# The second norm, its row scatters and the table weights, moved into the expert stage of a graph network block

### What does this kernel compute?

```python
x = x + _L0_gnn_ref(_layernorm(x), edge_index, edge_weight, ...)
x = x + _L0_ffn_ref(_layernorm(x)[None], ...)[0]                # 6 experts, top 2
x = x + _L1_gnn_ref(_layernorm(x), k, q, v and a linears, relation_att, relation_msg, ...)
x = x + _L1_ffn_ref(_layernorm(x)[None], ...)[0]
# in _L1_gnn_ref: a weight by type of node, then maps by relation
k, q, v = (_typed_matmul(h, W, node_type) for W in (k_linears, q_linears, v_linears))
q_att = jnp.einsum('nhd,rhde->rnhe', q, relation_att)
v_msg = jnp.einsum('nhd,rhde->rnhe', v, relation_msg)
```

### Which lines change?

Measuring, square root and scaling of the second norm go into `phase_experts`: for group c they run among the experts of group c + 1, for the last group behind its experts. The row scatters follow them there on GpSimd, behind those of the node numbers. The loops over groups of ScalarE and VectorE are unrolled. The weights of the tables, the relation maps and the list of node numbers are loaded in the expert stage, into buffers that outlive it. In `phase_tables` the first three loads of sorted rows are issued at once, the clearing of two row blocks of `q_dram` follows them, and ScalarE and VectorE wait for that clearing ahead of their first copies.

```diff
-def phase_experts(nc, s, xT, gate, weights):
+def phase_experts(nc, s, a, xT, gate, weights):
+        ROOT_AT = 5 * 2 * FH + 3
+        xn, std = sb("f_xn", [TP, NT, D]), sb("f_std", [TP, NT])
         @block.gpsimd
+            for t in range(NT):
+                pool.wait_ge(normed, t + 1)
+                pool.indirect_dma_start(out=s.xs_dram, out_offset=bass.IndirectOffsetOnAxis(ap=s.slot[:, t:t + 1], axis=0), in_=xn[:, t, :],
+                                        in_offset=None).then_inc(sent, 16)
             pool.wait_ge(named, 16 * NT)
+            pool.wait_ge(sent, 16 * NT)
         @block.sync
+            for n, name in enumerate(("q", "k", "v")):
+                for y in range(TYPES):
+                    sp.dma_start(s.wqkv[:, :, y, n * D:(n + 1) * D], a[f"L1_gnn_{name}_linears"][y].rearrange("(f p) n -> p f n", p=P)).then_inc(ahead, 16)
...
+            sp.wait_ge(named, 16 * NT)
+            sp.dma_start(s.node[:, :], s.node_dram.rearrange("(k p) o -> p (k o)", p=P), allow_slow_non_contiguous=True).then_inc(ahead, 16)
+            sp.wait_ge(ahead, 16 * (3 * TYPES + 3 * HEADS + 1))
         @block.scalar
+            def deviation(c):
+                group = slice(c * GT, (c + 1) * GT)
+                act.wait_ge(summed, (c + 1) * GT)
+                act.activation(std[:, group], s.mv[:, group, 1], ACT.Sqrt, bias=s.eps[0:TP, :]).then_inc(root, 1)
-            with act.Fori(0, NT // GT) as c:
+            for c in range(NG):
                 for n, (_, layer, e, m, q) in enumerate(hidden):
...
+                    if c and n == ROOT_AT:
+                        deviation(c - 1)
+            deviation(NG - 1)
         @block.vector
-            with dve.Fori(0, NT // GT) as c:
+            for c in range(NG):
                 for no, (_, e, k) in enumerate(outs):
...
+                    if c and no == GT - 1:
+                        measure(c - 1)
+                    if c and no == 2 * GT - 1:
+                        scale(c - 1)
+            dve.wait_ge(oa, NG * NO + OB)
+            measure(NG - 1)
+            scale(NG - 1)
 def phase_tables(nc, s, a, q_dram, kv_dram):
         @block.sync
-            (the loads of weights, maps and node numbers, now in phase_experts)
+            def draw(t):
+                sp.dma_start(x_rows[:, t % 3, :], s.xs_dram[t * P:(t + 1) * P, :]).then_inc(x_in[t % 3], 16)
+
+            for t in range(3):
+                draw(t)
             sp.wait_ge(z, 1)
             for n in range(2):
-                sp.dma_start(q_dram[N + n * TP:N + (n + 1) * TP, :], tab[0:TP, 0, 0, 0, :]).then_inc(w_in, 16)
-            sp.wait_ge(sorted_in, 16 * NT)
+                sp.dma_start(q_dram[N + n * TP:N + (n + 1) * TP, :], tab[0:TP, 0, 0, 0, :]).then_inc(cleared, 16)
         @block.gpsimd
-            (the 25 scatters of rows, now in phase_experts)
-            pool.wait_ge(w_in, 16 * NW)
         @block.scalar
-            for c in range(NG):
-                deviation(c)
-            act.wait_ge(scaled, 1)
+            act.wait_ge(cleared, 16 * 2)
             place_x(0)
         @block.vector
-            (measure and scale of the five groups, now in phase_experts)
-            dve.wait_ge(w_in, 16 * NW)
             att = rel[:, 0].rearrange("p f r d -> p (f r) d")
             dve.scalar_tensor_tensor(out=att, in0=att, scalar=1.0 / DK ** 0.5,
...
+            dve.wait_ge(cleared, 16 * 2)
             take(0)
         @block.tensor
-            pe.wait_ge(w_in, 16 * NW)
-            pe.wait_ge(scaled, 1)
             turn_x(0)
...
+                if t == 0:
+                    pe.wait_ge(scaled, 1)
```

More of the change, by code:

```diff
@@ L1073, in phase_experts @@
         HB, OB = 4, 4
+        ROOT_AT = 5 * 2 * FH + 3
         ids, away, nothing = sb("ids", [TP, NT], I32), sb("away", [P, SORTED], I32), sb("nothing", [P, D])
+        xn, std = sb("f_xn", [TP, NT, D]), sb("f_std", [TP, NT])
         filled, drawn, named = (s.sem("f_" + n) for n in ("filled", "drawn", "named"))
+        measured, summed, root, inverse, normed, sent, ahead = (s.sem("f_" + n) for n in ("measured", "summed", "root", "inverse", "normed", "sent", "ahead"))
         @block.gpsimd
@@ L1094, in _ @@
             sp.dma_start(s.xs_dram.rearrange("(p k) n -> p k n", p=P), nothing[:, :].unsqueeze(1).to_broadcast([P, SORTED, D])).then_inc(filled, 16)
+            for n, name in enumerate(("q", "k", "v")):
+                for y in range(TYPES):
+                    sp.dma_start(s.wqkv[:, :, y, n * D:(n + 1) * D], a[f"L1_gnn_{name}_linears"][y].rearrange("(f p) n -> p f n", p=P)).then_inc(ahead, 16)
+            for h in range(HEADS):
+                at = DK * (h % 2)
+                sp.dma_start(s.rel[at:at + DK, 0, h // 2, :, :], a["rel_attT"][:, h].rearrange("r e d -> e r d")).then_inc(ahead, 16)
+                sp.dma_start(s.rel[at:at + DK, 1, h // 2, :, :], a["L1_gnn_relation_msg"][:, h].rearrange("r d e -> d r e")).then_inc(ahead, 16)
+                sp.dma_start(s.pri[at:at + DK, (h // 2) * RELS:(h // 2 + 1) * RELS], a["priT"][h:h + 1, :].broadcast_to([DK, RELS])).then_inc(ahead, 16)
+            sp.wait_ge(named, 16 * NT)
+            sp.dma_start(s.node[:, :], s.node_dram.rearrange("(k p) o -> p (k o)", p=P), allow_slow_non_contiguous=True).then_inc(ahead, 16)
+            sp.wait_ge(ahead, 16 * (3 * TYPES + 3 * HEADS + 1))
         @block.tensor
@@ L1133, in _, with measure, scale @@
                     act.activation(to, s.bank[n % HB][:, 0:size], ACT.Relu, bias=b[layer][:, e * FH + m:e * FH + m + 1]).then_inc(ev, 1)
+                    if c and n == ROOT_AT:
+                        deviation(c - 1)
+            deviation(NG - 1)
         @block.vector
         def _(dve):
+            def measure(c):
+                for t in range(c * GT, (c + 1) * GT):
+                    dve.bn_stats(s.stats[:, t, :], s.x[:, t, :]).then_inc(measured, 1)
+                for t in range(c * GT, (c + 1) * GT):
+                    dve.wait_ge(measured, t + 1)
+                    dve.bn_aggr(s.mv[:, t, :], s.stats[:, t, :]).then_inc(summed, 1)
+            def scale(c):
+                group = slice(c * GT, (c + 1) * GT)
+                dve.wait_ge(root, c + 1)
+                dve.reciprocal(s.rstd[:, group], std[:, group]).then_inc(inverse, 1)
+                dve.wait_ge(inverse, c + 1)
+                for t in range(c * GT, (c + 1) * GT):
+                    dve.tensor_scalar(xn[:, t, :], s.x[:, t, :], s.mv[:, t, 0:1], s.rstd[:, t:t + 1], ALU.subtract, ALU.mult).then_inc(normed, 1)
             dve.sem_inc(oa, OB)
             dve.wait_ge(w_in, 16 * (3 * EX + 3))
-            with dve.Fori(0, NT // GT) as c:
-                wait_own(dve, s, oa, c * NO + OB)
-                dve.tensor_copy(gate_now[:, :, :], gate[:, bass.ds(c * GT, GT), :]).then_inc(gc, 1)
-                wait_own(dve, s, gc, c + 1)
+            for c in range(NG):
+                dve.wait_ge(oa, c * NO + OB)
+                dve.tensor_copy(gate_now[:, :, :], gate[:, c * GT:(c + 1) * GT, :]).then_inc(gc, 1)
+                dve.wait_ge(gc, c + 1)
                 for no, (_, e, k) in enumerate(outs):
-                    to = s.x[:, bass.ds(c * GT + k, 1), :].rearrange("p t n -> p (t n)")
+                    to = s.x[:, c * GT + k, :]
                     if no >= GT:
@@ L1252, in phase_ffn0 @@
         phase_router(nc, s, xT, gate, (rw1, rb1, rw2, rb2, r_in))
-        phase_experts(nc, s, xT, gate, (w, b, b3, w_in))
+        phase_experts(nc, s, a, xT, gate, (w, b, b3, w_in))
 def phase_tables(nc, s, a, q_dram, kv_dram):
@@ L1263, in sb @@
             return ctx.enter_context(nc.sbuf_tensor("t_" + name, shape, dt))
-        xn, std = sb("xn", [TP, NT, D]), sb("std", [TP, NT])
-        w, rel, pri = sb("wqkv", [P, FH, TYPES, W3]), sb("rel", [P, 2, FH, RELS, DK]), sb("pri", [P, FH * RELS])
-        node = sb("node", [P, SORTED], I32)
+        w, rel, pri, node = s.wqkv, s.rel, s.pri, s.node
         x_rows, xT = sb("x_rows", [P, 3, D]), sb("xT", [P, 2, FH, P])
@@ L1269, in phase_tables @@
         tab = sb("tab", [P, 2, RELS, 2, D])
-        names = ("w_in", "z", "scaled", "done", "root", "inverse", "normed", "sorted", "x_turned", "x_left", "mm", "out", "turned", "kv_left", "tab_mm", "tab_act", "tab_dve")
-        (w_in, z, scaled, done, root, inverse, normed, sorted_in, x_turned, x_left, mm, out, turned, kv_left, tab_mm, tab_act, tab_dve) = (s.sem("t_" + n) for n in names)
+        names = ("cleared", "z", "scaled", "x_turned", "x_left", "mm", "out", "turned", "kv_left", "tab_mm", "tab_act", "tab_dve")
+        (cleared, z, scaled, x_turned, x_left, mm, out, turned, kv_left, tab_mm, tab_act, tab_dve) = (s.sem("t_" + n) for n in names)
         x_in = [s.sem(f"t_x_in{k}") for k in range(3)]
         q_sent, t_sent = ([s.sem(f"t_{n}{k}") for k in range(2)] for n in ("q_sent", "t_sent"))
-        NW = 3 * TYPES + 3 * HEADS + 3
         kv_rows = kv_dram.rearrange("(n r) f -> n (r f)", r=RELS)
@@ L1286, in _ @@
         def _(sp):
```

(27 more changed lines are left out.)

### Where does the old version spend its time?

The page is one execution under the profiler, slowest core; times in us unless marked ns, Lnnn a source line. Parts: engine busy times, 40 slices in busy tenths (PEclk is TensorE's granted clock), DMA queues, the critical chain, the costliest instruction groups (busy, mean ns, idle before and its releaser), DMA issues. The chain is left out here.

```text
span 4467.3 us, 43732 instructions
## 1 busy us (share of the span) xinstructions
PE 3809.3 (85%) x13451; PEld 2278.4 (51%) x13451; DVE 1491.5 (33%) x3448; ACT 856.8 (19%) x2436; POOL 1057.5 (24%) x1026
## 2 busy tenths in 40 slices
PE   6678989999999999999999699959958888665793
PEld 3444544545455545555555377744436767533462
DVE  6762011011101010111011533344458898845004
ACT  2100011000101100111000233313324444302221
POOL 4777730000000000000000020022257777401103
PEclk9888999999999999999999799979979999876896
DMA  7784232332132323322332110025578888513222
GB/s 240 258 300 156 82 64 94 103 103 96 66 106 94 103 83 104 102 93 73 116 111 80 60 34 0 0 75 237 243 252 281 281 286 281 173 37 98 84 94 77
DMA packets 377706, 582.86 MB, mean 130 GB/s; under 512 B 78177, under 2 KB 327331, under 8 KB 374322
## 3 DMA queue, kind: packets, MB, share of 16 engines
q1 hardware_dynamic: 262854, 354.26, 23.8%
q0 software_dynamic: 62688, 174.03, 11.6%
q10 hardware_dynamic: 52033, 52.89, 3.9%
HBM read 457.27 MB, written 131.93 MB: 132 GB/s over the span
## 5 line engine op out<-in xcount | busy, mean ns | idle before, releaser
L785 PE MATMUL bank<-a_ring,hr 128*128 128x448 f32 (+1 forms) x2100 | 815.8, 550 | 77.6 <-DMA a_ring<-a_dram 74.7
L785 PEld LDWEIGHTS bank<-a_ring,hr 128*128 128x128 f32 (+1 forms) x2100 | 403.7, 194 | 483.5 <-issue 469.5
L699 DVE SCALAR_TENSOR_TENSOR g_scratch<-bank,b_hh,g_scratch 128x448 f32<-128x448 f32 x70 | 47.9, 684 | 1614.0 <-PE bank L810 1614.0
L785 PE MATMUL bank<-a_ring,x 128*128 128x448 f32 (+1 forms) x1400 | 533.8, 542 | 2.9 <-ACT x L492 2.9
L1530 POOL DMA_INDIRECT c_rows<-kv_dram,c_idx x416 | 451.7, 1086 | 153.2 <-issue 126.2
L423 POOL DMA_INDIRECT a_dram<-wt,addr x416 | 409.6, 985 | 190.7 <-issue 117.5
L1171 POOL MEMSET k_ones<- 125x125 f32 x1 | 0.2, 204 | 1898.1 <-ACTq L1157 1898.1
L785 PEld LDWEIGHTS bank<-a_ring,x 128*128 128x128 f32 (+1 forms) x1400 | 265.0, 190 | 267.4 <-issue 263.5
L810 PE MATMUL bank<-hT,w_hh 128*128 128x448 f32 x840 | 350.6, 540 | 2.9 <-DVE g_scratch L703 2.9
L1754 PE MATMUL bank<-c_sel,c_msg 128*128 128x128 f32 x1664 | 228.3, 294 | 62.9 <-DVE c_msg L1646 60.8
L1754 PEld LDWEIGHTS bank<-c_sel,c_msg 128*128 128x128 f32 x1664 | 208.5, 204 | 87.0 <-issue 52.3
(11 more groups left out here) (374 smaller groups left out, 4618.6 us busy)
## 6 DMA issues: line engine op xcount, KB each, us to landing
a_ring<-a_dram SPq DMA_DIRECT2D x140, 1120.0 KB
c_q_win<-q_dram SPq DMA_DIRECT2D x416, 128.0 KB
a_dram<-zero_row SPq DMA_DIRECT2D x7, 5600.0 KB, 19.6
a_ring<-a_dram ACTq DMA_DIRECT2D x35, 1120.0 KB
said<-kw_dram SPq DMA_DIRECT2D x37, 512.0 KB, 5.5
x_w<-in_L_ffn_w_dram SPq DMA_DIRECT2D x16, 1024.0 KB
g_scratch<-kw_dram SPq DMA_DIRECT2D x19, 512.0 KB, 5.1
a_virt<-a_dram ACTq DMA_DIRECT2D x7, 1300.0 KB
```

The costliest lines, as they stand in the source:

```text
L785: mm = pe.matmul(agg_bank[n % 2][f][:, 0:CH], hr[l % 2][0:m, t, f * P:(f + 1) * P], ring[0:m, (n * KGS + g) % AG, t % KG, :], start=(t == ...
```

### What were the times without the change?

| what | before |
|---|---|
| median of three runs | 4476.8 us (4473.59 to 4476.99) |
| the profiled execution: its own time, its span | 4469.06 us, 4467.3 us |
| PE busy, share of the span | 3809.3 us, 85% |
| DVE busy | 1491.5 us, 33% |
| ACT busy | 856.8 us, 19% |
| POOL busy | 1057.5 us, 24% |

### Faster or slower?

The edit saved 0.66% of the run time.

| what | before | after |
|---|---|---|
| median | 4475.26 us (six runs, the three above among them) | 4446.86 us (six runs) |
| the profiled execution: its time, its span | 4469.06, 4467.3 us | 4447.89, 4446.1 us |
| DVE, ACT busy | 1491.5, 856.8 us | 1490.8, 856.4 us |

The ratio is 0.9934, 95% interval 0.9924 to 0.9944: 28.4 us faster by the medians. The engines do the same work as before. Two rows of the page after, the span in 40 slices of about 111 us, show slice 27 with a 7 where the kernel before has a 5.

What follows compares the result with a forecast made beforehand. One chain, paced by 25 row scatters on GpSimd, was taken to bound the kernel between experts and tables. Norm, remaining scatters, landing, stage change, load to product and clearing summed to 22.2 us against 52.1, giving 4447 us, range 4439 to 4456.

Steps and rivals of the forecast that it cites:

- the scatters pace the stretch: Between last update of x and first typed product: 25 GpSimd scatters, 1.54 us each, pace most of 52.1 us.
- the last group's norm: Behind the last update of x: norm and first scatter, at most 6.3 us before, about 4 after the change.
- the last scatter lands and the stage changes: Behind the last scatter, before sorted rows are asked for: landing 3.8 us, then stage change 1.3 us.
- the clearing of q_dram: At the tables' start: two clears gate the first copy of x; much of the wait overlaps, so 2 us added.
- the two terms ahead of them: Behind the last update of x: norm with first scatter, about 4 us, and four more scatters, 6.2 us.
- the sum: Last update of x to first typed product: 22.2 us against 52.1, about 30 us off the path.
- the work added beside the experts: Expert stage: about 4.4 us of VectorE per group, one square root on ScalarE; TensorE delayed none, or 1 to 2 us.
- The way to a loss that the prediction named: Expert stage: nothing hidden, 5 x 7 = 35 us against 30, giving 4482 us; slower by over 0.2% had chance 0.02.

### Why was the prediction right, and which terms of its sum were off?

The change took four fifths of a serial chain out of a place where TensorE had nothing to do. Between the last update of x and the first product of the tables the kernel before spent 52.1 us, of which 25 row scatters on GpSimd, 1.54 us apart, took 37.0 from the first to the last. The kernel after spends 24.8 us there, 6.0 of them on the five scatters that are left. That is 27.3 us less, and the kernel's median fell by 28.4 us, from 4475.26 to 4446.86. The shorter chain of scatters is the main cause of the outcome, and it is shown: with all 25 scatters put back behind the experts and all else left as changed, the stretch grew to 56.4 us and the kernel took 4484.4 us, beside 4477.1 for the kernel before on the same chip (ratio 1.0017, interval 1.0007 to 1.0026). Moving the norm and the loads without the scatters gains nothing.

Point by point:

- That the scatters pace the stretch, so that removing 20 of them is worth about 30 us: right. The five that stay need 6.0 us from first to last, where 6.2 was forecast.
- That the last group's norm needs about 4 us up to its first scatter, without the stage change and the table load in front of it: right, 3.4 us.
- That the last scatter lands and the stage changes in 3.8 + 1.3 us: the landing was right, the stage change was mis-sized. The term took 7.7 us instead of 5.1. The 1.3 us fits a change at which GpSimd had been done for over 320 us. At the end of a block GpSimd runs a DRAIN, 2095 ns in both traces; before, that ran beside the experts, and after it stands behind the landing of the last scatter, with 1.5 us more behind it until the first row load. With SyncE waiting for that landing instead of GpSimd the term fell to 6.1 us.
- That the clearing of q_dram, issued behind three row loads, adds 2 us: right in kind, 0.9 short. From row loads to product took 7.7 us, and 4.8 with the clearing moved into the expert stage. The 2 us was a guess from a wait of 5.9 us in the kernel before, from the issue of the clearing at 2985.07 us to 2990.96.
- These two misses went the same way, 3.4 us together, and the two terms ahead of them took 0.8 less than forecast, so the stretch is 24.8 us instead of 22.2. The median still came out at 4446.9 for 4447, and that close a hit is luck: the sum started from a median of 4476.8 and took off 30 us, while before came to 4475.3 over six runs and the stretch gave 27.3, which makes 4448.0; runs of one kernel scatter by several us.
- That the work added beside the experts costs TensorE nothing: right. VectorE got 16 us more to do there and GpSimd 24, and the stage took 386.4 us against 386.1.
- The way to a loss that the prediction named, 4.4 us of VectorE and two table loads in each group, as ScalarE alternates between Relu and square root: it didn't come. One table load of 1283 ns stands in the whole stage, ahead of the first of five square roots, and the Relus behind it ran on without another. The Trainium skill, "ScalarE: Activation LUTs", section "Table sets: the hidden batching unit", says that cheap functions, Relu among them, are in every set; the trace agrees, with one load for five square roots among 240 Relus. The same page gives about 1283 ns for a load in its section "What ACT_TABLE_LOAD costs", which is what both traces have. It adds about 1380 ns of drain to each switch, and here the trace differs: the square root starts 0.01 us after the load, and the load 0.02 us after the Relu ahead of it.
- What the prediction left out: it treated the moved loads as a matter of course. Before, SyncE issued them from 2963.3 to 2985.0 us, under the scatters, and they were off the path. With the scatters gone they would have been on it: put back at the head of the tables they made the stretch 18.8 us longer, and the kernel took 4468.3 us (ratio 0.9974). Neither move is worth its share without the other: with norm and scatters moved but not the loads the kernel gains 9 us by its medians (4468.3 against 4477.1), with norm and loads moved but not the scatters nothing, with all three 28. What the norm's move is worth by itself was not measured; the norm ahead of the first scatter took 6.3 us before, with a stage change and a table load in it, and 3.4 after.

### What carries over to other kernels?

When a chain in an idle stretch is shortened, look at what ran in its shadow: here loads whose issue takes 17 us would have become the new chain, and had to move with it. Work of an engine with slack can be hung beside a stage that another engine paces, cut into pieces shorter than its waits, here 2 us into idle times of 8. That smaller pieces were needed for it is not shown; no other placement ran. And the price of a stage change depends on who arrives last: take it from a change at which that engine had just been busy.

### What did the runs show of the hardware?

- GpSimd's drain at the end of a block takes 2.1 us even where its last transfer has already landed: it began at 2978.1 us, 0.2 us after the wait for the landing ended, and took 2095 ns, the same as before, when it followed the scatters of the node numbers. TensorE's and VectorE's drains (2108 and 2010 ns in the kernel after) began at 2961.1 and 2967.4 us, while they still worked, and were over before GpSimd's began.
- An indirect scatter of 125 rows of 1 KB lands 3.5 to 4.0 us after its start (median 3.8 of the 25 in the kernel after), 1.19 us of which is GpSimd's own work, and such scatters come 1.49 us apart. The Trainium skill, "DMA: Bandwidth & Descriptors", section "Anatomy of one DMA — SWDGE (gpsimd) path", gives 2.0 us plus the bytes over 436e3 per us for a transfer on GpSimd's path; for 128,000 bytes that is an estimate of 2.3 us. Counted from the start the trace has more, and behind GpSimd's own work it has 2.3 to 2.8 us.
- TensorE was granted 0.51 to 0.52 of its clock in the idle stretch in both kernels, about its lower level of 1.2 GHz, and 0.99 in the tables behind it. That the stretch is half as long did not change the granted clock in either place.
